# Mixer: layer norm statistics of seven batches on ScalarE instead of VectorE

### What is the reference?

```python
x = x + 0.5 * ffn(layernorm(x), gate_w, experts)      # routed experts
x = x + mixer(layernorm(x), W_in, conv_w, ...)        # a state space scan over 2048 steps
x = x + 0.5 * ffn(layernorm(x), gate_w, experts)

def layernorm(x, eps=1e-5):                           # over the last axis, 256 wide
    return (x - mean(x)) / sqrt(var(x) + eps)

def mixer(x):                                         # per batch
    x_ssm, res = split(x @ W_in.T)                    # 512 + 512
    x_conv = silu(causal_conv4(x_ssm) + conv_b)
    delta = softplus(x_conv)
    h_t = exp(delta_t * A) * h_(t-1) + x_conv_t**2    # 512 rows x 16 states
    y = x_conv * sum_n(h) * silu(res) + D * x_conv
    return y @ W_out.T
```

### What does the change do?

For batches 1 to 7 VectorE no longer runs bn_stats and bn_aggr. ScalarE sums each of the 16 rows groups of x1 by an Identity pass with accum_out, turns the sums of a half into the negative mean, and sums the squared distances by a Square pass with accum_out: 32 passes of 128x256 and two small ones for each batch. Their elementwise output goes to the two picked_t buffers, which are not in use in those slots. The passes stand in ScalarE's slots 27 to 30 and 36 to 39, eight sums and then eight squares for each half. In a slot they stand after the decay and the copies, and before gate_res, activate, soft_exp, soft_log and square. rstd is made in slots 30 and 39 of ScalarE; shift stays in slots 31 and 40 of VectorE. Batch 0 keeps the old way.

```diff
--- before.py
+++ after.py
@@ -786,6 +786,8 @@
     rstd = sb("m_rstd", [P, T])
     shift = sb("m_shift", [P, T])
     eps = sb("m_eps", [P, 1])
+    row_sum, neg_mean, spread_sum = stats[:, :, 0], moments[:, :, 0], moments[:, :, 1]
+    passed_row = [tile[:].rearrange("p k n -> p (k n)") for tile in picked_t]
     ps_states = ctx.enter_context(nc.psum_tensor("ps_states", [P, NT], F32))
     ps_sum = [ps_states[:, c * CH:(c + 1) * CH] for c in range(C)]
     ps_proj = [ps(f"ps_proj{i}") for i in range(2)]
@@ -798,6 +800,7 @@
 
     decay_ready = sem("decay_ready")
     state_ready = sem("state_ready")
+    rows_summed, mean_done, spread_done = (sem(n) for n in ("m_rows_summed", "m_mean_done", "m_spread_done"))
     pair_added = [sem(f"pair_added{i}") for i in range(NC)]
     pair_used, sum_opened, sum_begun = sem("pair_used"), sem("sum_opened"), sem("sum_begun")
     setup = sem("m_setup")
@@ -1153,23 +1156,23 @@
                 dve.wait_ge(back_in[i], (nb - 1) * 16 * TH)
             nc.vector.tensor_copy(row_now[:], g.token_row[:, bass.ds(nb, 1), :].rearrange("p a s -> p (a s)")).then_inc(rows_set, 1)
 
-        def measure(nb, t):
-            if t % TH == 0:
-                dve.wait_ge(x_in[t // TH], nb * 16)
-            nc.vector.bn_stats(stats[:, t, :], x1[:, t, :]).then_inc(stats_done, 1)
-
-        def aggregate(nb, i):
-            dve.wait_ge(stats_done, nb * T + (i + 1) * TH)
+        def aggregate_early(i):
+            dve.wait_ge(stats_done, (i + 1) * TH)
             dve.sem_inc(g.passed_dve, 1)
             for t in range(i * TH, (i + 1) * TH):
                 nc.vector.bn_aggr(moments[:, t, :], stats[:, t, :]).then_inc(moments_done, 1)
 
+        def scales_early(i):
+            half = slice(i * TH, (i + 1) * TH)
+            dve.wait_ge(rstd_done, i + 1)
+            dve.wait_ge(moments_done, (i + 1) * TH)
+            nc.vector.scalar_tensor_tensor(shift[:, half], moments[:, half, 0], -1.0, rstd[:, half], ALU.mult, ALU.mult
+                                           ).then_inc(shift_done, 1)
+
         def scales(nb, i):
             half = slice(i * TH, (i + 1) * TH)
             dve.wait_ge(rstd_done, 2 * nb + i + 1)
-            dve.wait_ge(moments_done, nb * T + (i + 1) * TH)
-            nc.vector.scalar_tensor_tensor(shift[:, half], moments[:, half, 0], -1.0, rstd[:, half], ALU.mult, ALU.mult
-                                           ).then_inc(shift_done, 1)
+            nc.vector.tensor_tensor(shift[:, half], neg_mean[:, half], rstd[:, half], ALU.mult).then_inc(shift_done, 1)
 
         def gate(b, j):
 
@@ -1223,11 +1226,6 @@
                     if more and q == SET:
                         set_slots(b + 2)
                     for i in range(2):
-                        for t in range(TH):
-                            if q == STATS[i] + t // 4:
-                                measure(b + 1, i * TH + t)
-                        if q == SCALE[i]:
-                            aggregate(b + 1, i)
                         if q == SCALE[i] + 2:
                             scales(b + 1, i)
 
@@ -1266,14 +1264,14 @@
             join(p)
             measure_pair(p)
             if p == G2 // 2 - 1:
-                aggregate(0, 0)
+                aggregate_early(0)
             if p == G2 // 2:
-                scales(0, 0)
+                scales_early(0)
             if p == G2 // 2 + 2:
                 copy_early(1)
-        aggregate(0, 1)
+        aggregate_early(1)
         copy_early(3)
-        scales(0, 1)
+        scales_early(1)
         dve.wait_ge(shift_done, 2)
         for t in range(ON_ACT, T):
             nc.vector.tensor_scalar(early(NORMED, t), x1[:, t, :], rstd[:, t:t + 1], shift[:, t:t + 1], ALU.mult, ALU.add
@@ -1303,12 +1301,46 @@
                 nc.scalar.activation(routed[(s - 1) % NY][:], ps_rows[0][:, CH - D:CH], ACT.Identity,
                                      scale=gate_now[:, s - 1:s]).then_inc(routed_scaled, 1)
 
+        def sum_row(nb, t):
+
+            if t % TH == 0:
+                act.wait_ge(x_in[t // TH], nb * 16)
+                act.wait_ge(expert_done, (nb + 1) * SL)
+                act.wait_ge(spread_done, (nb - 1) * T + t)
+            else:
+                act.wait_ge(rows_summed, (nb - 1) * T + t - (t % TH > 1))
+            nc.scalar.activation(passed_row[t % 2], x1[:, t, :], ACT.Identity, accum_out=row_sum[:, t:t + 1]
+                                 ).then_inc(rows_summed, 1)
+
+        def mean_of_rows(nb, i):
+            half = slice(i * TH, (i + 1) * TH)
+            act.wait_ge(rows_summed, (nb - 1) * T + (i + 1) * TH)
+            act.wait_ge(shift_done, 2 * nb + i - 1)
+            nc.scalar.mul(neg_mean[:, half], row_sum[:, half], -1.0 / D).then_inc(mean_done, 1)
+
+        def sum_spread(nb, t):
+
+            if t % TH == 0:
+                act.wait_ge(mean_done, 2 * (nb - 1) + t // TH + 1)
+                act.wait_ge(rows_summed, (nb - 1) * T + t + TH)
+            else:
+                act.wait_ge(spread_done, (nb - 1) * T + t - (t % TH > 1))
+            nc.scalar.activation(passed_row[t % 2], x1[:, t, :], ACT.Square, bias=neg_mean[:, t:t + 1],
+                                 accum_out=spread_sum[:, t:t + 1]).then_inc(spread_done, 1)
+
         def deviation(nb, i):
             half = slice(i * TH, (i + 1) * TH)
-            act.wait_ge(moments_done, nb * T + (i + 1) * TH)
+            act.wait_ge(spread_done, (nb - 1) * T + (i + 1) * TH)
             act.wait_ge(normed, count((nb - 2) * T + (i + 1) * TH))
+            nc.scalar.activation(rstd[:, half], spread_sum[:, half], ACT.Ln, bias=eps[:, 0:1], scale=1.0 / D).then_inc(log_done, 1)
+            act.wait_ge(log_done, 2 * nb + i + 1)
+            nc.scalar.activation(rstd[:, half], rstd[:, half], ACT.Exp, scale=-0.5).then_inc(rstd_done, 1)
+
+        def deviation_early(i):
+            half = slice(i * TH, (i + 1) * TH)
+            act.wait_ge(moments_done, (i + 1) * TH)
             nc.scalar.activation(rstd[:, half], moments[:, half, 1], ACT.Ln, bias=eps[:, 0:1]).then_inc(log_done, 1)
-            act.wait_ge(log_done, 2 * nb + i + 1)
+            act.wait_ge(log_done, i + 1)
             nc.scalar.activation(rstd[:, half], rstd[:, half], ACT.Exp, scale=-0.5).then_inc(rstd_done, 1)
 
         def normalise(nb, t):
@@ -1443,7 +1475,15 @@
                         read_bank(b + item[0], item[1])
                     if not last:
                         for i in range(2):
-                            if q == SCALE[i] + 3:
+                            for t in range(TH):
+                                if q == STATS[i] + t // 4:
+                                    sum_row(b + 1, i * TH + t)
+                            if q == STATS[i] + 2:
+                                mean_of_rows(b + 1, i)
+                            for t in range(TH):
+                                if q == STATS[i] + 2 + t // 4:
+                                    sum_spread(b + 1, i * TH + t)
+                            if q == STATS[i] + 3:
                                 deviation(b + 1, i)
                             for t in range(TH):
                                 if q == SCALE[i] + 4 + t // 4:
@@ -1485,13 +1525,13 @@
             nc.scalar.copy(x1t[:].rearrange("p k (n t) -> p t k n", t=T)[:, 2 * i:2 * i + 2],
                            ps_rows[i % 2][:].rearrange("p (t k n) -> p t k n", t=2, k=KD)).then_inc(early_copied[0], 1)
 
-        deviation(0, 0)
+        deviation_early(0)
         act.wait_ge(shift_done, 1)
         for t in range(TH):
             normalise_early(t)
         copy_early(0)
         copy_early(2)
-        deviation(0, 1)
+        deviation_early(1)
         act.wait_ge(shift_done, 2)
         for t in range(TH, ON_ACT):
             normalise_early(t)
```

### Where does the old version spend its time?

How to read it: one execution, slowest core, us unless ns; L and a number is a source line. 1 busy time by engine, 2 the same in 40 slices (tenths; PEclk the granted TensorE clock), 3 DMA queues, 4 the chain that set the end, 5 groups by cost and what they waited for, 6 DMA issues and landing times. The chain is left out here.

```text
span 3660.6 us, 29671 instructions
## 1 busy us (share of the span) xinstructions
PE 2687.9 (73%) x9236; PEld 1502.0 (41%) x9236; DVE 3106.0 (85%) x2609; ACT 2101.0 (57%) x2235; POOL 1330.9 (36%) x894
## 2 busy tenths in 40 slices
PE   6503778899889789889988988998897755035563
PEld 4402333454345346435534634543353544024342
DVE  7796489999999999999999999999999867972222
ACT  6101567876777877788687778768767452001111
POOL 0003364436345344544724534360111100036665
PEclk8556899999999999999989989999999875567776
DMA  8103377788678778868877787885676581034667
GB/s 337 50 0 102 88 166 176 152 180 185 151 161 170 174 172 169 188 143 175 184 156 171 160 181 155 179 191 124 122 148 139 116 314 70 0 122 141 209 221 249
DMA packets 146177, 575.60 MB, mean 157 GB/s; under 512 B 22096, under 2 KB 73872, under 8 KB 99216
## 3 DMA queue, kind: packets, MB, share of 16 engines
q0 software_dynamic: 76704, 400.61, 52.8%
q1 hardware_dynamic: 69360, 173.68, 12.8%
HBM read 154.72 MB, written 119.60 MB: 75 GB/s over the span
## 5 line engine op out<-in xcount | busy, mean ns | idle before, releaser
L1213 DVE TENSOR_TENSOR_SCAN state<-state,drive 128x2048 f32<-128x2048 f32 x512 | 2224.8, 4406 | 51.0 <-ACT state L1419 50.9
L1419 ACT ACTIVATE state<-delta,neg_a 128x2048 f32<-128x2048 f32 x512 | 1018.6, 2004 | 216.8 <-DMA delta<-xc 88.8
L1670 PE MATMUL ps_states<-state,ident 128*128 128x512 f32 x1792 | 842.9, 615 | 80.7 <-DMA state<-state 67.2
L1094 POOL DMA_DIRECT2D state<-state x255 | 235.5, 924 | 1295.1 <-DVE state L1213 1280.7
L1572 PE MATMUL ps_proj<-x1t,w_in 128*128 128x512 f32 x1024 | 509.6, 642 | 92.0 <-ACT res L1368 32.6
L1670 PEld LDWEIGHTS ps_states<-state,ident 128*128 128x128 f32 x1792 | 344.5, 198 | 477.0 <-issue 378.3
L1588 PE MATMUL ps_proj<-conv_in,tap 128*128 128x512 f32 x1024 | 487.0, 627 | 54.5 <-ACT conv_in L1332 33.6
L1023 POOL DMA_INDIRECT picked<-normed_rows,slot_now x112 | 356.5, 3183 | 97.8 <-PE ps_rows L1553 53.3
L1039 POOL DMA_INDIRECT x<-routed_rows,row_now x112 | 353.2, 3154 | 34.6 <-issue 34.6
L1572 PEld LDWEIGHTS ps_proj<-x1t,w_in 128*128 128x128 f32 x1024 | 205.2, 205 | 374.7 <-issue 273.3
L1588 PEld LDWEIGHTS ps_proj<-conv_in,tap 128*128 128x128 f32 x1024 | 203.1, 201 | 319.5 <-issue 279.8
(11 more groups left out here) (301 smaller groups left out, 3101.9 us busy)
## 6 DMA issues: line engine op xcount, KB each, us to landing
state<-state POOLq DMA_DIRECT2D x255, 1024.0 KB, 7.1
delta<-xc POOLq DMA_DIRECT2D x24, 1024.0 KB
normed_rows<-rows_in SPq DMA_DIRECT2D x8, 2048.0 KB
x_rows<-x SPq DMA_DIRECT2D x16, 1024.0 KB, 7.6
normed_rows<-rows_mid SPq DMA_DIRECT2D x8, 2048.0 KB
f_total<-x_rows SPq DMA_DIRECT2D x8, 2048.0 KB
routed_rows<-f_routed SPq DMA_DIRECT2D x128, 128.0 KB
out<-f_total SPq DMA_DIRECT2D x8, 2048.0 KB
```

Source lines behind the costliest of these rows:

```text
L1094: nc.gpsimd.dma_start(out=state[held(q)][:], in_=state[held(q - 1)][:], accum_op=ALU.add).then_inc(pair_landed(b, q // 2)[0], 16)
L1213: nc.vector.tensor_tensor_scan(state[held(q)][:], state[held(q)][:], drive[j % 2][:], 0.0, ALU.mult, ALU.add).then_inc(state_ready, 1)
L1419: nc.scalar.activation(state[held(q)][:], delta[j % 2][:], ACT.Exp, scale=g.neg_a[:, j, n:n + 1]).then_inc(decay_ready, 1)
L1670: mm = nc.tensor.matmul(ps_sum[c][:], g.ident[:], state[held(q)][:, c * CH:(c + 1) * CH], start=(opening and n == 1), stop=(n == N - 1))
```

### What were the times without the change?

| what | value |
| --- | --- |
| time, median of 3 runs | 3662.2 us (3660.28 to 3662.22) |
| time of the profiled execution | 3662.2 us, span 3660.6 us |
| VectorE busy | 3106.0 us, 85% of the span |
| TensorE busy (matmul) | 2687.9 us, 73% |
| ScalarE busy | 2101.0 us, 57% |
| scan, L1213 | 512 times, 4406 ns each, 2224.8 us; idle before them 51.0 us |
| decay, L1419 | 512 times, 2004 ns each, 1018.6 us; idle before them 216.8 us |
| bn_stats of the mixer's loop, L1159 | 112 times, median 411 ns |

### Faster or slower?

The edit cost 1.3% of the run time.

The changed kernel takes 3709.93 us (median of 6 runs, 3703.74 to 3714.44), the kernel before 3662.21 us beside it: ratio 1.013, 95% interval 1.0117 to 1.0143. It is slower by 47.7 us, where the prediction had 86, and it lies at the very edge of the predicted range, 0.07 us under its lower end.

A forecast was written before the change was run, and what follows sets the result against it. VectorE's scans set the mixer's pace, but at slot 44 VectorE waits for ScalarE: 21 us added less about 7 and 2.5 absorbed, about 12 per batch, 81 in seven, plus a few for slower passes: 3748 us, 3710 to 3790.

The forecast's parts named there:

- what VectorE was relieved of: VectorE, per batch: bn_stats, bn_aggr and waits for x and rstd, 9.5 us, gained only if ScalarE kept its lead.
- ScalarE waits about 4 us for x: ScalarE slot 27: the first sums stand ahead of soft_log and wait about 4 us, so all behind comes later.
- The passes were to take 16.6 us and the means 0.7 us: ScalarE, per batch: 32 passes at four normalisations per 2.08 us take 16.6 us, the two means some 0.7 us.
- What was allowed for slower passes: ScalarE: accumulating passes may outlast normalisations; each tenth of a microsecond is 3 us per batch, a few allowed.
- about 7 us fall into the 9.04 us wait of slot 32: ScalarE, decay of slot 32: its 9.04 us DMA wait takes up about 7 of the 21 us added.
- About 2.5 us fall into waits for TensorE: ScalarE, per batch: waits for TensorE such as the 1.32 us one take up about 2.5 us.
- 11.8 was forecast without the allowance: ScalarE at slot 44: some 11 to 12 us per batch are left, before any allowance for slower passes.
- Nothing behind slot 44 gives it back: Slots behind 44: the scans bound them, so the loss stays, about 12 us per batch, 81 us in seven.
- The other side: Rival: x lands early, ScalarE's idle time takes nearly all passes, VectorE keeps 9.5 us per batch; about 3600 us; faster 0.05.

### Why was the prediction right in its direction and wrong in its size?

The main cause: when slot 44 of each batch starts is decided by the chain on ScalarE in slots 27 to 44, in the kernel before already, and not by VectorE's work there, although VectorE is the busier engine. The chain holds one long wait, ahead of the decay of slot 32, for a DMA that adds xc to the step sizes (the step addition below). With the statistics left out on both engines the kernel took 3662.14 us beside 3659.91 us for the kernel before, so what VectorE was relieved of, up to 9.5 us per batch, brought no gain that can be measured. What the change adds to ScalarE beyond its idle time is the loss of 47.7 us: in the profiles a batch takes (2343.06 - 755.59) / 5 = 317.49 us, where it took (2298.90 - 745.23) / 5 = 310.73 us.

The forecast of 3748 us meant 12.3 us per batch, the profiles show 6.8. Step by step, for one batch, with the two traces set against each other at the scan of slot 23 (1167.67 us in the kernel before, 1183.16 us in the changed one, so 15.49 us are taken off the latter). This batch loses 7.9 us up to the scan of slot 44. Over batches 1 to 6 that scan starts 108.0 to 110.8 us after the scan of slot 23 in the kernel before and 116.9 to 117.1 us in the changed one, 7.4 us more in the mean.

- ScalarE waits about 4 us for x, ahead of soft_log: right, 4.06 us. Without that wait, with a constant tile in place of x in the first four sums, the kernel took 3689.59 us instead of 3709.93.
- The passes were to take 16.6 us and the means 0.7 us, priced by the normalisation (a scaled and shifted pass of the same size): too much, and this is one of the two terms that failed. The stretches of ScalarE that they fill add up to 15.7 us. The eight groups of four take 1.60 us at best for sums and 1.98 us for squares, the reading of the accumulator included, where four normalisations take 2.08 us. What was allowed for slower passes, some 0.7 us per batch, was not needed either: 2.3 us per batch too much in all.
- Of the added time about 7 us fall into the 9.04 us wait of slot 32: this is the other term that failed, 2.0 us per batch. All 9.04 us were taken up, and in none of the seven batches is a wait left there. I had let the step addition move with soft_log, the activation that makes the step sizes. In the kernel before GpSimd issues it at 1190.76 us, although soft_log had ended at 1187.9 us: GpSimd first carried out a gather of x, until 1190.17 us, and a state addition. In the changed kernel soft_log is 5.89 us late and the issue, at 1209.93 us, only 3.68 us late. ScalarE reaches the decay of slot 32 at about 1227.0 us, 2.4 us later than before, and the addition has landed by then.
- About 2.5 us fall into waits for TensorE: near, 2.8 us with the waits for DMAs. The waits ahead of a copy before soft_log (1.38 to 1.13 us), of the turned rows (3.05 to 0.77), of a conv copy (1.05) and of slot 30's buffer (0.75) went down, those of the conv_in copies (1.32 to 2.27) and of slot 36's buffer (0 to 0.56) went up.
- So 19.8 us added and 11.9 us taken up leave 7.9 us at slot 44, where 11.8 was forecast without the allowance.
- Nothing behind slot 44 gives it back: nearly. VectorE's wait for TensorE ahead of the first unit's y in slot 22 shrank from 2.29 to 1.49 us, 0.8 us.
- The other side, 3600 us if ScalarE keeps its lead: it was priced wrongly, not only unlikely. With no statistics anywhere nothing was gained.

So of the 5.5 us per batch that the forecast had too much, about 2.3 are the price of the passes, 2.0 the wait of slot 32, 0.3 the other waits and 0.8 what comes back behind slot 44.

The waits of ScalarE in the kernel before that became shorter (start, us, engine, line, operation, [idle before]):

```profile
1195.19 2.00 ACT L1419 ACTIVATE state<-delta,neg_a 128x2048 f32<-128x2048 f32 x1 [0.75 <-DMA state<-state]
...
1236.75 1.90 ACT L1324 COPY x1t<-ps_rows 128x512 f32<-128x512 f32 x2 [3.05 <-PE ps_rows L1567]
...
1250.67 0.59 ACT L1339 COPY delta<-ps_proj 128x512 f32<-128x512 f32 x1 [1.05 <-PE ps_proj L1588]
```

GpSimd, one state addition and the step addition, first in the kernel before, with the gather ahead of them, and then after:

```profile
1186.21 3.96 POOL L1039 DMA_INDIRECT x<-routed_rows,row_now  x1 [0.30 <-issue]
1190.17 1.02 POOL L1094 DMA_DIRECT2D state<-state  x1
1190.76 1.34 POOL L1084 DMA_DIRECT2D delta<-xc  x1
```

```profile
1205.66 1.02 POOL L1097 DMA_DIRECT2D state<-state  x1
1209.93 0.89 POOL L1087 DMA_DIRECT2D delta<-xc  x1 [3.25 <-ACT delta L1430]
```

Where the loss sits: with only the first half's passes the kernel took 3671.79 us (+11.9), with only the second half's 3699.53 us (+39.6). The first half stands ahead of ScalarE's longest wait, the second in a stretch that has only short ones. That the two add up to 51.5 and not to 47.7 us lies within the spread of the runs. But the parts don't simply add: with all passes and no wait for x the kernel took 3689.59 us, 9.9 us less than with the second half's passes alone, though it does more. The traces show where. In both, the decay of slot 32 starts 41.5 and 41.9 us after the scan of slot 23; behind it ScalarE waits for TensorE ahead of the two conv_in copies of slot 33, for 0.17 and 1.13 us in the first kernel and for 1.97 and 2.19 us in the second (2.27 and 1.13 us in the changed kernel). Why TensorE is later in one than in the other was not tried and stays open. So how the loss of 6.8 us per batch divides among the wait for x, the passes and TensorE is known only to some 3 us, the difference between these two kernels (4.16 and 1.30 us of waits for TensorE).

In the changed kernel soft_log needed nothing of x and yet started only behind the fourth sum, 5.89 us late. The Trainium skill, "PSUM — Partial Sum Buffer", section "Engine vs sequencer instructions", says that ScalarE's queue is strictly first in, first out; the trace agrees.

### What carries over to other kernels?

An engine that is busy for 97% of a stage on average (VectorE in the kernel before, 1509.74 of 1554 us between 745 and 2299 us) can still be the follower in a part of it: look there for its short waits on another engine (here 0.2 to 1.2 us ahead of single scans) before pricing what it is relieved of. Work that moves to another engine costs what is left of it after that engine's own waits behind it have taken up their share, up to the next point where the pace-setting engine waits for it; so price it place by place, by the waits that follow. Where the wait is for a DMA, look up what its issue was held back by: here the work ahead of it came 5.89 us later and the issue only 3.68 us. And in a queue that runs in order, an instruction that waits for late data holds up everything behind it. A place behind what others wait for would avoid that; it was not tried here.

### What was not expected of the hardware?

Reading ScalarE's accumulator is an instruction of its own, 0.19 us each, as the trace of the changed kernel shows. Back to back, a sum of 128x256 with its reading starts every 0.40 us, and a square with a bias from memory every 0.49 us. Four normalisations of the same size, with two operands from memory, take 2.07 us, 0.59 us each with the next one starting before the last has ended. So two passes with their readings cost ScalarE less than two normalisations.
